# Windowed attention on eight cores: scores and maxima one half quad ahead of the exponentials, reciprocals one half behind

**Profile.** The page is one execution under the profiler, slowest core; times in us unless marked ns, Lnnn a source line. Parts: engine busy times, 40 slices in busy tenths (PEclk is TensorE's granted clock), DMA queues, the critical chain, the costliest instruction groups (busy, mean ns, idle before and its releaser), DMA issues.

```text
span 927.5 us, 43312 instructions; the slowest of 8 cores (919.8 to 927.5 us)
## 1 busy us (share of the span) xinstructions
PE 743.6 (80%) x16596; PEld 596.5 (64%) x16596; DVE 745.9 (80%) x3367; ACT 765.0 (82%) x2978; POOL 640.2 (69%) x1706
## 2 busy tenths in 40 slices
PE   0000279999899999999989899999999999999986
PEld 0000267877777777777767677777777777777764
DVE  5688958888788888888878788888888888888874
ACT  0000049999999999999989999999999999999995
POOL 5150026667787887788867788888888877878873
PEclk9999999999999999999999999999999999999999
DMA  8999934224133222323241323232323123222101
GB/s 239 322 334 331 323 91 123 54 66 150 45 93 90 66 77 73 118 49 94 49 131 43 88 51 119 69 94 52 103 85 94 49 87 93 49 52 72 25 15 47
DMA packets 44589, 97.45 MB, mean 105 GB/s; under 512 B 10208, under 2 KB 29152, under 8 KB 41312
## 3 DMA queue, kind: packets, MB, share of 16 engines
q1 hardware_dynamic: 42528, 94.54, 34.2%
q10 hardware_dynamic: 1856, 0.15, 0.1%
HBM read 52.18 MB, written 8.39 MB: 65 GB/s over the span
## 4 chain that ended last, share of the span: by engine, by line
ACT 70%; PE 12%; issue 9%; DMA 3%; POOL 2%; ACTq 2%; DVE 1%; DVEq 0%; POOLq 0%
ACT probs L529 38%; ACT pt_sb L536 16%; ACT q_all L518 6%; ACT k_all L506 5%; ACT o_parts L546 5%; PE s_bank L398 3%; PE o_bank L443 2%; ACTq L487 2%; PE t_bank L415 2%; PE kq_bank L348 2%; DMA bias_raw<-pce_d 2%; POOL bias_all L600 1%; DVE probs L741 1%; PE y_bank L455 1%; PE v_bank L373 1%
## 5 line engine op out<-in xcount | busy, mean ns | idle before, releaser
L639 POOL TENSOR_SCALAR probs<-probs,inv_sum 128x144 f32<-128x144 f32 x1024 | 389.7, 397 | 176.8 <-DVE inv_sum L750 169.3
L529 ACT ACTIVATE probs<-probs,minus_max 128x144 f32<-128x144 f32 x1024 | 411.8, 408 | 20.1 <-DVE minus_max L741 18.2
L741 DVE CUSTOM_DVE_ANT_0 probs<-s_bank,bias_all 128x144 f32<-128x144 f32 x1024 | 253.1, 303 | 46.8 <-PE s_bank L398 36.3
L415 PE MATMUL t_bank<-ident,probs 128*128 128x128 f32 x1024 | 204.1, 281 | 56.4 <-ACT pt_sb L536 51.4
L536 ACT ACTIVATE pt_sb<-th_bank 64x256 f32<-64x256 f32 x512 | 192.2, 375 | 6.9 <-PE t_bank L415 2.4
L529 ACT ACTIVATION_READ_ACCUMULATOR probs<-probs,minus_max 128x1 f32 x1024 | 196.7, 192 | 0.0
L415 PEld LDWEIGHTS t_bank<-ident,probs 128*128 128x128 f32 x1024 | 115.9, 141 | 123.3 <-POOL probs L639 103.7
L398 PE MATMUL s_bank<-k_all,q_diag 64*32 64x144 f32 x8192 | 187.4, 289 | 8.7 <-issue 5.2
L628 POOL TENSOR_TENSOR q_diag<-q_all,head_mask 128x128 f32<-128x128 f32 x512 | 188.4, 399 | 7.0 <-ACT q_all L518 7.0
L757 DVE COPY pt_sb<-t_bank 128x512 f32<-128x512 f32 x256 | 171.7, 671 | 1.6 <-PE t_bank L415 1.6
L750 DVE RECIPROCAL inv_sum<-row_sum 128x2 f32<-128x2 f32 x512 | 83.4, 163 | 78.6 <-ACT probs L529 69.9
(11 more groups left out here) (54 smaller groups left out, 648.8 us busy)
## 6 DMA issues: line engine op xcount, KB each, us to landing
k_all<-x_image_d SPq DMA_DIRECT2D x64, 512.0 KB, 11.2
v_all<-v_stage SPq DMA_DIRECT2D x288, 64.0 KB, 2.1
v_all<-v_all SPq DMA_DIRECT2D x98, 128.0 KB, 2.4
x_band<-x_d SPq DMA_DIRECT2D x9, 1024.0 KB, 6.4
y_strip<-x_own_d SPq DMA_DIRECT2D x8, 1024.0 KB, 6.4
out_d<-y_strip SPq DMA_DIRECT2D x7, 1024.0 KB, 4.8
v_all<-v_all SPq DMA_DIRECT2D x14, 160.0 KB, 2.7
out_d<-y_strip SPq DMA_DIRECT2D x1, 768.0 KB, 4.4
```

What stands on the lines that cost most here:

```text
L415: mm = nc.tensor.transpose(keys_first[:, place, r], probs[:, J % 2, pair, r, cb:cb + TILE_CB].rearrange("p c b k -> p (c b k)"), ident[:])
L529: nc.scalar.activation(w, w, ACT.Exp, bias=minus_max[:, J % 2, n:n + 1], scale=-1.0, accum_out=row_sum[:, J % 2, n:n + 1]).then_inc(exp_do ...
L639: nc.gpsimd.tensor_scalar(w, w, inv_sum[:, J % 2, n:n + 1], 1.0, ALU.mult, ALU.mult).then_inc(normed, 1)
L741: nc.vector.tensor_tensor_reduce(out=window(J % 2, i, r), in0=s_bank[r][:, WIN_KEYS * (i % 2):WIN_KEYS * (i % 2 + 1)].rearrange("p (c k) - ...
```

**Timings so far.**

| | before |
|---|---|
| time, median of 3 runs | 930.97 us (930.46 to 931.63) |
| the profiled execution's own time | 930.1 us |
| its span, slowest core | 927.5 us (cores: 919.8 to 927.5) |
| ScalarE (ACT) busy | 765.0 us (82%) |
| VectorE (DVE) busy | 745.9 us (80%) |
| TensorE (PE) busy | 743.6 us (80%) |
| GpSimd (POOL) busy | 640.2 us (69%) |

**Task.**

```python
proj = xt @ w_in.T + b_in                 # xt: 4x4 blocks of _gn(x)
q, kv = proj[..., :256], proj[..., 256:]  # kv then gathered from the 3x3 blocks around
scores = jnp.einsum('bhvnqd,bhvnkd->bhvnqk', q, k) * scale + amask
attn = jax.nn.softmax(scores, axis=-1)
out = jnp.einsum('bhvnqk,bhvnkd->bhvnqd', attn, v)
out = out @ w_out.T + b_out
x = x + out                               # x: (2, 128, 256, 256) float32
```

**Modification.** TensorE's step J holds the scores of (J, second half) and (J+1, first half) in place of (J, first) and (J, second); VectorE's adds of bias move likewise, its reciprocals of the second half go to the start of the next step, and one wait for free `probs` is now taken per half. GpSimd spreads q two quads ahead. ScalarE no longer takes the exponentials of the first half quad between the first projections.

```diff
--- before.py
+++ after.py
@@ -464,8 +464,8 @@
                 project_v(n)
             for J in range(STEPS):
                 for side in range(2):
-                    if J < ALL_QUADS and (J, side) != (0, 0):
-                        scores(J, side)
+                    if J + side < ALL_QUADS:
+                        scores(J + side, 1 - side)
                     if 0 <= J - 1 < ALL_QUADS:
                         transposes(J - 1, side)
                     if J % 2 == 1 and 0 <= J - 3 < ALL_QUADS:
@@ -550,16 +550,13 @@
             nc.scalar.activation(row_sum[:, 0, 0:1], ident[:, 0:1], ACT.Exp)
             act.wait_ge(bias_ready, 1)
             for n in range(AHEAD):
-                if n == EARLY:
-                    exps(0, 0)
-                    exps(0, 1)
                 keep_k(n)
                 bias_q(n)
             for J in range(STEPS):
                 if J % 2 == 0 and J >= 4:
                     keep_o(J // 2 - 2)
                 for i in range(4):
-                    if J < ALL_QUADS and (J > 0 or i > 1):
+                    if J < ALL_QUADS:
                         exps(J, i)
                     if i in (1, 3) and 0 <= J - 1 < ALL_QUADS:
                         keep_pt_halves(J - 1, i // 2)
@@ -651,16 +648,17 @@
                 ins.then_inc(k_shifted, 1)
 
             spread_q(0)
+            spread_q(1)
             for J in range(ALL_QUADS):
                 norms(J, 0)
-                if J + 1 < ALL_QUADS:
-                    spread_q(J + 1)
                 norms(J, 1)
                 n = PIECE_AT.get(J + 1, 0)
                 if n >= 2 * PIECES:
                     shift_k(n)
-                for i in range(2, 4):
-                    norms(J, i)
+                if J + 2 < ALL_QUADS:
+                    spread_q(J + 2)
+                norms(J, 2)
+                norms(J, 3)
 
         @block.vector
         def _(dve):
@@ -730,9 +728,9 @@
 
             def add_bias(J, i):
                 G, t = divmod(J, QUADS)
-                if i == 0:
-
-                    dve.wait_ge(t_made, at(J * 2 - 2))
+                if i % 2 == 0:
+
+                    dve.wait_ge(t_made, at(J * 2 + i // 2 - 3))
                 dve.wait_ge(s_made, at(J * 2 + i // 2 + 1))
                 col = 0 if t == 0 and i == 0 else 2 if t == QUADS - 1 and i == 3 else 1
                 for r in range(2):
@@ -790,34 +788,33 @@
                     add_bias(0, 1)
             for J in range(STEPS):
 
-                n = PIECE_AT.get(J + 1)
                 live = J < ALL_QUADS
+                if 0 <= J - 1 < ALL_QUADS:
+                    invert(J - 1, 2)
+                    invert(J - 1, 3)
                 if J % 2 == 1 and J >= 5:
                     residual((J - 5) // 2)
-                if live and J > 0:
-                    add_bias(J, 0)
-                    add_bias(J, 1)
+                if live:
+                    add_bias(J, 2)
+                    add_bias(J, 3)
                 if J % 2 == 0 and J >= 4:
                     split_o(J // 2 - 2)
+                if 0 <= J - 1 < ALL_QUADS:
+                    keep_pt(J - 1, 0)
+
                 if live:
                     invert(J, 0)
-                if 0 <= J - 1 < ALL_QUADS:
-                    keep_pt(J - 1, 0)
-                if live:
                     invert(J, 1)
                 if J in PIECE_AT:
                     keep_v(PIECE_AT[J])
-                if live:
-                    add_bias(J, 2)
-                    add_bias(J, 3)
-                    invert(J, 2)
+                if J + 1 < ALL_QUADS:
+                    add_bias(J + 1, 0)
+                    add_bias(J + 1, 1)
                 if 0 <= J - 1 < ALL_QUADS:
                     keep_pt(J - 1, 1)
-                if live:
-                    invert(J, 3)
-                if n is not None:
-                    round_x(n)
-                    split_x(n)
+                if J + 1 in PIECE_AT:
+                    round_x(PIECE_AT[J + 1])
+                    split_x(PIECE_AT[J + 1])
             residual(ALL_QUADS // 2 - 1)
```

More of the change, by code:

```diff
@@ L791, in _ @@
             for J in range(STEPS):
-                n = PIECE_AT.get(J + 1)
                 live = J < ALL_QUADS
+                if 0 <= J - 1 < ALL_QUADS:
+                    invert(J - 1, 2)
+                    invert(J - 1, 3)
                 if J % 2 == 1 and J >= 5:
                     residual((J - 5) // 2)
-                if live and J > 0:
-                    add_bias(J, 0)
-                    add_bias(J, 1)
+                if live:
+                    add_bias(J, 2)
+                    add_bias(J, 3)
                 if J % 2 == 0 and J >= 4:
                     split_o(J // 2 - 2)
-                if live:
-                    invert(J, 0)
                 if 0 <= J - 1 < ALL_QUADS:
@@ L806, in _ @@
                 if live:
+                    invert(J, 0)
                     invert(J, 1)
```

**Forecast.** The prediction took ScalarE to bound the kernel after the prologue, lacking nearly only waits for maxima. Gains of 4 us before 400 us, about 5 from 400 to 800 and 2.5 after sum to 11.5 us: 919.5 us, between 912 and 929.

**After the run.** The kernel now needs 1.3% less time.

The changed kernel takes 918.69 us (median of 4 runs, 918.05 to 919.98), the kernel before 931.0 us (median of 4, 930.46 to 931.63). The ratio is 0.9869, with a 95% interval of 0.9852 to 0.9886: 12.3 us less. The profiled execution of the changed kernel took 919.98 us, 10.1 us less than the profiled one of before (930.1 us), and its slowest core spans 918.0 us against 927.5 us. In what follows traces are compared with traces, so differences of about 10 us are to be explained there. A view without a core named is of the slowest core, 5 before and 7 now. Medians are over all executions, while ratios leave out those in which the cores of one die ran longer at a lower granted clock.

What follows compares the result with a forecast made beforehand.

Steps and rivals of the forecast that it cites:

- ScalarE bounds the loop, and its waits for maxima are what it lacks: After the prologue: ScalarE is the bound; its exponentials wait 20.1 us over the run, 18.2 of it for maxima from VectorE.
- The lead is some 3 us, as long as the longest wait: Scores ahead of the transposes: a maximum is there half a quad, some 3 us, before its exponential.
- Before 400 us 4 of 10.5 us of waits come back: Before 400 us: 4 of 10.5 us gained, since in the first strip throughput limits more than order.
- TensorE's throughput is the limit there: First strip: a piece projected in every quad, TensorE busy 140.00 of 150 us; throughput limits more than order.
- Between 400 and 800 us 5 of 6.2 us come back, and after that 2.5 of 3.4: Exponentials' waits: about 5 of 6.2 us gained from 400 to 800 us, 2.5 of 3.4 us after 800 us.
- The 3.4 us: Exponentials' waits after 800 us, reckoned as 20.1 - 10.5 - 6.2; 2.5 us of them expected as gain.
- Later reciprocals cost nothing: VectorE's reciprocals come later in the changed kernel; no cost was expected.
- The spread of q was weighed only as a risk: GpSimd's spread of q, ahead of two normalisations: no cost expected, as GpSimd is busy only 106.86 of 150 us.
- The wait that it did name, for the piece biased in the same step: First strip: the spread of q waits for the piece biased at the end of the same step; no cost expected.
- The way to the other side, copies out of PSUM 0.1 us late in every quad: Late second-half transposes delay ScalarE's copies 0.1 us in each of 128 quads, nothing gained: 944 us; slower by over 0.2%: 0.09.

**Why the prediction was right.**

The forecast was 919.5 us, from 912 to 929; 918.69 us were measured. The main cause of the gain is that scores and their maxima are made half a quad earlier, so that ScalarE, which bounds the kernel, no longer has to wait for a maximum. Its wait for maxima went from 18.2 us to none; with all other parts of the change made but the scores left in their old order it was 18.4 us and the kernel took 928.32 us.

- **ScalarE bounds the loop, and its waits for maxima are what it lacks.** It held. From 450 to 600 us ScalarE's busy time rose from 143.01 to 146.94 of 150 us. But the waits were not all: in the kernel before most maxima came at the last moment (0.08 us ahead in the median), and the exponentials behind the copies of o began some 0.08 us late (median) without any idle time to be seen. Of the 7.7 us by which strips 1 to 7 became shorter, averaged over the cores, 4.2 us are idle time and 3.5 us are overlap that was lost to late starts, in which ScalarE counts as busy. The prediction has no term for them.
- **The lead is some 3 us, as long as the longest wait.** The size was right: maxima are now ready 3.2 us (first halves) and 2.5 us (second halves) ahead in the median. That the lead works by absorbing lateness is shown by adding some. With the scores of one quad in each of the last 7 strips made three times, which holds TensorE up by 1.44 us each time, the kernel before lost 7.2 us and the changed one 2.7 us, so the gap widened from 12.3 to 16.2 us. What the lead buys is less than its length, however. Of a hold-up of 12.16 us the changed kernel absorbed about 1.4 us and the kernel before about 0.4, as ScalarE's copies of the transposes have no lead and wait in its place.
- **Before 400 us 4 of 10.5 us of waits come back.** The size came out (4.1 us averaged over the cores, though single cores gained from 0.4 to 7.9 us), but not from fewer waits in the first strip: there 5.2 us of waits for maxima turned into 5.6 us of waits for projections and transposes, and the strip became 1.4 us shorter all the same. That TensorE's throughput is the limit there fits its 142.32 busy of 150 us; no run tests it.
- **Between 400 and 800 us 5 of 6.2 us come back, and after that 2.5 of 3.4.** The direction was right, the terms too large: 3.6 us and 1.7 us, averaged over the cores and taken at the quads that end at 403 and 804 us in the kernel before. The 3.4 us were wrong at the start. They are the 20.1 us of all idle time ahead of the exponentials less two stretches of waits for maxima alone; waits for maxima are 18.2 us in all, which leaves 1.5. ScalarE's waits for them in the kernel before, from 800 us on:

```profile
ACT probs L529 <- DVE minus_max L741: 1.4, 5, 0.4
```

- **Later reciprocals cost nothing.** They neither cost nor help beside the lead: with them back in their old places the kernel took 919.0 us.
- **The spread of q was weighed only as a risk.** This is what the prediction left out. Spreading q two quads ahead is a condition of the gain: with the scores ahead but q spread only one quad ahead, and reciprocals in their old places, the kernel took 1165.87 us, 25% more than before, as GpSimd's spread, TensorE's scores and VectorE's reciprocals then form a ring of 7.6 to 8.8 us a quad. The prediction's sum took the early spread as given, which the change did provide. The wait that it did name, for the piece biased in the same step, is there (GpSimd waits 26.1 us for q instead of 7.0) and did not keep the first strip from becoming shorter.
- **The way to the other side, copies out of PSUM 0.1 us late in every quad.** It did not happen: between 400 and 800 us ScalarE waits 0.5 us for transposes. But the place was well chosen, as these copies have no lead, and what lateness is still paid is paid there. After a gap of TensorE of 2.11 us they waited 2.0 us.

The terms sum to 11.5 us; the stages of the traces, averaged over cores, give 9.5 us, the profiled executions 10.1 us and the medians 12.3 us. So the mechanism was right, but that the forecast lies within 1 us of the result is in part luck: the terms for the waits were too large, and the late starts, which they left out, filled the place. Some 2 of the 12 us also come without the lead (928.32 against 930.45 us, ratio 0.9962 to 0.9988), and they sit in the late starts (ScalarE 2.3 us less busy in strips 1 to 6, with the waits for maxima whole); whether the early spread of q or the moved reciprocals bring them there was not separated.

**What to carry to other kernels.**

Where the inputs of the bounding engine come at the last moment, make them one stage earlier. Part of what that gives shows in the longest waits of the view and in how much equal stages differ. Another part shows in no wait at all, since the engine's instructions overlap: compare when an input is complete with when its reader begins. What a lead buys ends where the next input of the same engine has none. Before moving a producer ahead, follow its own inputs, since an engine with a fixed order puts everything behind the first operand that isn't ready; here one small multiplication left in its old place turned a gain of 1.3% into a loss of 25%. Where another engine is nearly full (142 of 150 us), the same lead mostly renames the wait.

**What the runs showed of the hardware.**

- 32 matmuls of 64 rows by 32 columns, in an order that goes round the head pairs, take 0.72 us (22.5 ns each). With each pair repeated five times behind itself, 160 took 12.88 us (80.5 ns each); with the whole round repeated, 96 took 2.20 us (22.9 ns each). The Trainium skill, "TensorEngine Tiling (Array Packing)", section Key Properties, says that different tiles of the array can load weights and multiply in parallel; the trace agrees, and shows that repeats right behind each other lose it, by a factor of 3.6. They use the same tile and write the same place in PSUM; which of the two costs the time was not separated.
- TensorE's stream had gaps of 2.36 and 2.11 us inside a row of matmuls that waited for nothing in the profile, and with both the granted clock was at 1.2 GHz for 3.4 us, from 0.1 us before the end of the one gap and from 1.4 us after the end of the other. The traces do not tell their cause.
- ScalarE begins an instruction before the one ahead has ended: an exponential starts 356 ns after the start of a copy that lasts 470 ns. A wait that is shorter than this overlap of some 0.11 us shows in the profile as busy time and not as a wait.
